# Attention with image tokens, first batch: where the image keys lie, when they are stored, and how projections are dealt out to the early steps

### What does this kernel compute?

```python
B, S, D = hidden_states.shape                      # 32, 256, 640; context 32 x 256 x 1024
text, ip_h = encoder_hidden_states[:, :end_pos], encoder_hidden_states[:, end_pos:]   # 248 and 8 tokens
q = _split_heads(hidden_states @ w_q, HEADS)
k = _split_heads(text @ w_k, HEADS)
v = _split_heads(text @ w_v, HEADS)
out_text = _merge_heads(_sdpa(q, k, v))
mask_ip = _ip_mask(bbox, B, S, hidden_states.dtype)
k_ip = _split_heads(ip_h @ w_k_ip, HEADS)
v_ip = _split_heads(ip_h @ w_v_ip, HEADS)
out_ip = _merge_heads(_sdpa(q, k_ip, v_ip, mask=mask_ip))
out = (out_text + out_ip) @ w_out + b_out + residual
```

### What was edited?

The image keys move from a buffer inside `qk` to the second slot of x's two parts, one half of the keys in each, and their DRAM copy is laid out by halves. The store to DRAM is issued in step 4 of the first batch rather than in step 2, as two DMAs. The load of the second batch's x goes from step 2 to step 5, and waits for the store, since it is split into that slot; GpSimd splits the context first and x after it. The load of the constant key rows moves from step 2 to step 1, and ScalarE's copies of them from step 3 to step 2. The wait of the third query chunk for the store is gone. The order of the projections is the same, but the table of the first batch gives the ten steps 13, 8, 13, 10, 11, 8, 10, 7, 7 and 10 blocks; before they were 10, 9, 10, 9, 12, 9, 7, 11, 9 and 11.

```diff
     WORK_FIRST = [
-        ([("q", 0, 0, 5)], [("k", 0, 0, 5)]),
-        ([("k", 0, 5, 8), ("v", 0, 0, 2)], [("v", 0, 2, 6)]),
-        ([("v", 0, 6, 8), ("q", 1, 0, 3)], [("q", 1, 3, 5), ("k", 1, 0, 3)]),
-    ] + WORK[3:]
+        ([("q", 0, 0, 5)], [("k", 0, 0, 8)]),
+        ([("v", 0, 0, 4)], [("v", 0, 4, 8)]),
+        ([("q", 1, 0, 5)], [("k", 1, 0, 8)]),
+        ([("v", 1, 0, 8)], [("q", 2, 0, 2)]),
+        ([("q", 2, 2, 5)], [("k", 2, 0, 8)]),
+        ([("v", 2, 0, 4)], [("v", 2, 4, 8)]),
+        ([("q", 3, 0, 5)], [("k", 3, 0, 5)]),
+        ([("k", 3, 5, 8)], [("v", 3, 0, 4)]),
+        ([("v", 3, 4, 8)], [("q", 4, 0, 3)]),
+        ([("q", 4, 3, 5)], [("k", 4, 0, 8)]),
+    ]
...
+    SPLITS_FIRST = [[], [], [], [("c", 0)], [("c", 1)], [("c", 2)], [("c", 3)], [("x", 0)], [("x", 1)], [("x", 2)]]
...
-    k_ip_dram = nc.dram_tensor("k_ip_dram", (P, B, CHUNKS, 2, IP), F32, kind="Internal").ap()
+    k_ip_dram = nc.dram_tensor("k_ip_dram", (2, P, B, CHUNKS, IP), F32, kind="Internal").ap()
...
+        ip_keys = [t[:, 1, :, :].rearrange("p n s -> p (n s)").rearrange("p (b c i) -> p b c i", c=CHUNKS, i=IP)
+                   for t in (xT_hi, xT_lo)]
...
-        kip = sb("kip", [P, 2, CHUNKS, 2, IP], F32R)
+        kip = sb("kip", [P, 2, 2, CHUNKS, IP], F32R)
...
-                    sp.dma_start(kip[:, odd, :, :, :].bitcast(F32), k_ip_dram[:, b, :, :, :]).then_inc(
+                    sp.dma_start(kip[:, odd, :, :, :].bitcast(F32), k_ip_dram[:, :, b, :, :].rearrange(
+                        "j p c i -> p j c i")).then_inc(
                         k_ip_loaded[odd], 16)
...
-                        if first(b) and s == 2:
+                        if first(b) and s == 1:
                             sp.wait_ge(w_split, ROWS_DVE)
                             sp.wait_ge(w_split_late, len(ROWS_POOL))
                             sp.dma_start(probsT[ROWS:P, 1, 0, :, :], key_rows).then_inc(key_rows_loaded, 16)
+                        if first(b) and s == 4:
                             sp.wait_ge(acc_free, CHUNKS)
-                            sp.dma_start(k_ip_dram, ip_keys.bitcast(F32)).then_inc(k_ip_saved, 16)
+                            for part in range(2):
+                                sp.dma_start(k_ip_dram[part], ip_keys[part].bitcast(F32)).then_inc(k_ip_saved, 16)
                         if s == (2 if first(b) else 0) and cur and not last(b):
                             sp.wait_ge(acc_full, item_number(b, ORDER[0]))
                             sp.dma_start(ctx_in[:, turn % 2, :, :], ctx_cols[b + 1]).then_inc(ctx_loaded, 16)
+                        if s == (5 if first(b) else 0) and cur and not last(b):
+                            if first(b):
+                                sp.wait_ge(k_ip_saved, 32)
+                                sp.wait_ge(k_ip_first, 2)
                             sp.dma_start(x_in[:, (turn + 1) % 2, :, :], x_cols[b + 1]).then_inc(x_loaded, 16)
...
-                        for kind, n in SPLITS[s] if cur else []:
+                        for kind, n in (SPLITS_FIRST if first(b) else SPLITS)[s] if cur else []:
...
                         if s == 2 and cur and not last(b):
+                            pool.wait_ge(ctx_loaded, 16 * (b + 2))
+                        if s == (6 if first(b) else 2) and cur and not last(b):
                             pool.wait_ge(x_loaded, 16 * (b + 2))
-                            pool.wait_ge(ctx_loaded, 16 * (b + 2))
...
-                    if first(b) and item == ("q", QK_SLOTS - 1):
-                        act.wait_ge(k_ip_saved, 16)
...
-                        if first(b) and s == 3:
+                        if first(b) and s == 2:
                             act.wait_ge(key_rows_loaded, 16)
                             for slot in range(STACKS):
                                 nc.scalar.activation(stacked[ROWS:P, slot, :, 1, :], probsT[ROWS:P, 1, 0, :, :], ACT.Copy) \
...
-                            nc.vector.tensor_copy(kip[:, 0, :, :, :], ip_keys[:, 0, :, :, :].bitcast(F32)) \
-                                .then_inc(k_ip_first, 1)
+                            for part in range(2):
+                                nc.vector.tensor_copy(kip[:, 0, part, :, :], ip_keys[part][:, 0, :, :].bitcast(F32)) \
+                                    .then_inc(k_ip_first, 1)
```

More of the change, by code:

```diff
@@ L214, in decoupled_cross_attention @@
     v_ip_dram = nc.dram_tensor("v_ip_dram", (B * IP, D), F32, kind="Internal").ap()
-    k_ip_dram = nc.dram_tensor("k_ip_dram", (P, B, CHUNKS, 2, IP), F32, kind="Internal").ap()
+    k_ip_dram = nc.dram_tensor("k_ip_dram", (2, P, B, CHUNKS, IP), F32, kind="Internal").ap()
+    assert B * IP == QB * P == S
     with ExitStack() as held:
@@ L255, in decoupled_cross_attention @@
         stacked = sb("stacked", [P, STACKS, HC, 2, S], F32R)
-        AT = (QK_SLOTS - 1) * 4 * S
-        with nc.sbuf_tensor("ip_keys", [P, AT + B * CHUNKS * 2 * IP], F32R) as room:
-            ip_keys = room[:, AT:AT + B * CHUNKS * 2 * IP].rearrange("p (b c j i) -> p b c j i", c=CHUNKS, j=2, i=IP)
         qk = sb("qk", [P, QK_SLOTS, 4, S], F32R)
@@ L433, in period @@
                             if first(b):
-                                sp.wait_ge(k_ip_saved, 16)
+                                sp.wait_ge(k_ip_saved, 32)
                             else:
@@ L653, in _ @@
                         act.wait_ge(acc_full, n + 1)
-                        nc.scalar.activation(ip_keys[:, :, n, 0, :], ip_blocks(n), ACT.Copy).then_inc(hi_done, 1)
+                        nc.scalar.activation(ip_keys[0][:, :, n, :], ip_blocks(n), ACT.Copy).then_inc(hi_done, 1)
                     else:
@@ L811, in _ @@
                         dve.wait_ge(hi_done, n + 1)
-                        nc.vector.tensor_tensor(ip_keys[:, :, n, 1, :], ip_blocks(n), ip_keys[:, :, n, 0, :].bitcast(F32),
+                        nc.vector.tensor_tensor(ip_keys[1][:, :, n, :], ip_blocks(n), ip_keys[0][:, :, n, :].bitcast(F32),
                                                 ALU.subtract).then_inc(acc_free, 1)
@@ L843, in split_lo @@
                         if c == 0 and first(b):
-                            dve.wait_ge(k_ip_first, 1)
+                            dve.wait_ge(k_ip_first, 2)
                         elif c == 0:
@@ L847, in split_lo @@
                         nc.vector.tensor_copy(qk[:, stack_slot(turn, c), 2:4, TEXT:S],
-                                              kip[:, b % 2, c, :, :].bitcast(F32)).then_inc(kip_copied, 1)
+                                              kip[:, b % 2, :, c, :].bitcast(F32)).then_inc(kip_copied, 1)
                 def period(b, turn, prev, cur):
```

### What did one profiled run look like?

How to read it: one execution, slowest core, us unless ns; L and a number is a source line. 1 busy time by engine, 2 the same in 40 slices (tenths; PEclk the granted TensorE clock), 3 DMA queues, 4 the chain that set the end, 5 groups by cost and what they waited for, 6 DMA issues and landing times.

```text
span 1999.8 us, 45712 instructions
## 1 busy us (share of the span) xinstructions
PE 1973.5 (99%) x16568; PEld 1873.2 (94%) x16568; DVE 1204.5 (60%) x3266; ACT 1207.7 (60%) x4029; POOL 668.2 (33%) x1447
## 2 busy tenths in 40 slices
PE   8899999999999999999999999999999999899999
PEld 8899999999999999999999999999999998899999
DVE  8566666666666666666666666666666666633333
ACT  7566666666676666666666666667666666311111
POOL 0333333333333333333333333333333333333332
PEclk9899999999999999999999999999999999999999
DMA  8767777776777766767777677776767768576665
GB/s 320 141 125 124 124 129 129 126 125 124 123 128 129 127 123 124 123 123 129 129 129 125 123 123 128 125 125 122 125 118 114 118 124 161 148 239 220 232 221 185
DMA packets 170161, 286.43 MB, mean 143 GB/s; under 512 B 18496, under 2 KB 122432, under 8 KB 165728
## 3 DMA queue, kind: packets, MB, share of 16 engines
q1 hardware_dynamic: 169664, 283.46, 69.9%
q10 hardware_dynamic: 288, 0.26, 0.0%
HBM read 113.93 MB, written 43.91 MB: 79 GB/s over the span
## 4 chain that ended last, share of the span: by engine, by line
PE 95%; DVE 1%; DMA 1%; issue 1%; ACT 1%; SPq 0%; ACTq 0%; DVEq 0%
PE acc L957 72%; PE scores L1064 8%; PE scoresT L1079 7%; PE pv L1047 7%; DMA stacked<-qk 1%; PE acc L986 0%; ACT scores L691 0%; DVE neg_max L865 0%; PE scoresT L1001 0%; DVE wv_lo L787 0%; DMA spare<-in_L_xattn_w_k_ip_dram 0%; PE pv L986 0%; PE scores L1001 0%; PE scores L986 0%; PE pv L1001 0%
## 5 line engine op out<-in xcount | busy, mean ns | idle before, releaser
L691 ACT ACTIVATE scores<-scores,neg_max 128x248 f32<-128x248 f32 x1280 | 564.1, 441 | 271.3 <-DVE neg_max L865 271.2
L740 ACT ACTIVATE probsT<-scoresT 128x1024 f32<-128x1024 f32 x320 | 332.3, 1039 | 186.2 <-PE scoresT L1079 186.2
L569 POOL TENSOR_TENSOR shift<-neg_max,logs 128x8 f32<-128x8 f32 x320 | 64.6, 202 | 1038.5 <-ACT logs L704 954.7
L865 DVE TENSOR_REDUCE neg_max<-scores 128x4 f32<-128x992 f32 x320 | 377.7, 1180 | 0.0
L957 PE MATMUL acc<-cT_hi,wk_lo 128*128 128x248 f32 (+1 forms) x1304 | 362.1, 278 | 0.0
L957 PE MATMUL acc<-cT_hi,wk_hi 128*128 128x248 f32 x1280 | 358.2, 280 | 0.0
L957 PE MATMUL acc<-cT_lo,wk_hi 128*128 128x248 f32 x1280 | 355.2, 278 | 0.0
L957 PE MATMUL acc<-wv_hi,cT_hi 128*128 128x320 f32 x1024 | 321.6, 314 | 0.5 <-DVE wv_lo L787 0.4
L957 PE MATMUL acc<-wv_lo,cT_hi 128*128 128x320 f32 x1024 | 317.1, 310 | 0.0
L957 PE MATMUL acc<-wv_hi,cT_lo 128*128 128x320 f32 x1024 | 317.0, 310 | 0.0
L691 ACT ACTIVATION_READ_ACCUMULATOR scores<-scores,neg_max 128x1 f32 x1280 | 264.6, 207 | 0.0
(11 more groups left out here) (129 smaller groups left out, 4107.4 us busy)
## 6 DMA issues: line engine op xcount, KB each, us to landing
stacked<-qk SPq DMA_DIRECT2D x480, 256.0 KB, 5.8
ctx_in<-in_ctx_cols_dram SPq DMA_DIRECT2D x32, 1024.0 KB, 8.5
x_in<-in_x_cols_dram SPq DMA_DIRECT2D x32, 640.0 KB, 10.1
attn_dram<-attnT SPq DMA_DIRECT2D x160, 128.0 KB, 4.1
late<-attn_dram SPq DMA_DIRECT2D x30, 640.0 KB, 7.1
late<-in_x_dram SPq DMA_DIRECT2D x30, 640.0 KB, 5.1
out_dram<-x_in SPq DMA_DIRECT2D x16, 640.0 KB, 6.1
out_dram<-ctx_in SPq DMA_DIRECT2D x15, 640.0 KB, 6.0
```

Source lines behind the costliest of these rows:

```text
L569: nc.gpsimd.tensor_tensor(shift[:, r, :, :], neg_max[:, r, :, :], logs[:, r, :, :], ALU.subtract).then_inc(shift_step, 1)
L691: ins = nc.scalar.activation(scores[:, h, 0:TEXT], scores[:, h, 0:TEXT], ACT.Exp, bias=neg_max[:, r, 0, h:h + 1], accum_out=sums[:, r, 0, ...
L740: nc.scalar.activation(probsT[:, probs_slot(g), t, :, :], scoresT[:, :, :], ACT.Exp).then_inc(probsT_done, 1)
L865: nc.vector.tensor_reduce(neg_max[:, r, 0, :], scores[:, :, 0:TEXT], AX.X, ALU.max, negate=True).then_inc(max_done, 1)
```

### What were the times without the change?

| what | value |
|---|---|
| time, median of 3 runs | 2002.84 us (2002.74 to 2004.38) |
| the profiled execution's own time | 2001.76 us |
| its span | 1999.8 us |
| TensorE matmul busy | 1973.5 us (99%) |
| VectorE, ScalarE busy | 1204.5 us (60%), 1207.7 us (60%) |
| GpSimd busy | 668.2 us (33%) |
| DMA of stacks (480 issues of 256 KB), median to landing | 5.8 us |
| x load (640 KB), context load (1024 KB), median to landing | 10.1 us, 8.5 us |

### Faster or slower?

New time over old: 0.9961, so close to no change.

| | before | after |
|---|---|---|
| time, median of 6 runs | 2003.70 us | 1995.31 us (1994.80 to 1996.69) |
| ratio | | 0.9961, 95% interval 0.9950 to 0.9972 |
| span of the profiled execution | 1999.8 us | 1992.7 us |
| TensorE matmul busy | 1973.5 us | 1970.3 us |
| start of the seventh unit's scores (first step of the second batch) | 93.40 us | 86.22 us |

The kernel is faster by 5.6 to 10.0 us (0.28 to 0.50%). The last line says where: of the 7.1 us between the two spans, 7.2 are there when the second batch begins, and the rest of the kernel neither adds nor takes. The start is that of the first score matmul in TensorE's timeline. Of the 8.4 us between the medians, the two traces thus show 7.1; the other 1.3 are in neither: the profiled execution before (2001.76 us) was faster than each of the six timed ones, and the profiled one after (1994.80 us) is the fastest of its six.

The account below looks back on a forecast made before the run. TensorE, busy 99% of the span, sets the time; removable idle and half-clock time 2.0 + 1.4 + 4.0 + 3.0 = 10.4 us, about 2 us back, net 8.5 us, giving 1994.3 us, range 1991.0 to 1999.5.

Parts of the forecast that it names:

- The second stack: First batch: store and x load moved behind it, 1.9 MB less ahead, 7 us; lands near 64 us, removing TensorE's 4.0 us wait.
- The first stack: First batch: first scores come six blocks later (44 against 38), so TensorE's wait of about 2.0 us should go.
- The term that was mis-sized: First batch: about 2 us expected back, from shorter late steps of 7 blocks and constant-row copies holding up ScalarE.
- The other side that the prediction named: Third stack queues behind the store; taking 15.8 us it lands at 79, returning 5 us wait, 3 half clock: 2002 us.
- An x load late for the second batch: Second batch: x load arriving late as well as the third stack would make the time 2006 us.

### Why was the prediction right, and which of its terms was off?

**The main cause.** In the first batch TensorE no longer waits for the stacks of query and key parts that the scores multiply, and so runs no stretch at half clock behind such a wait. Before, those waits took 6.0 us, and two stretches of TensorE's work ran at a granted clock of about 0.5 (the lower level, 1.2 of 2.4 GHz), from about 57 to 60 us and from 71.3 to 77.2 us. TensorE's waits for a stack in the kernel before (total, times, longest; 30 to 200 us), and two stretches of one microsecond behind the first of them (columns as in the stages above, the granted clock third from the end):

```profile
PE scores L1064 <- DMA stacked<-qk: 6.0, 2, 4.0
```
```profile
57.00:58.00 1.00, 1.00 (x5) 1.00 (x5) 0.55 (x2) 1.00 (x2) 0.00 (x0) 0.50 0.96 410
59.00:60.00 1.00, 1.00 (x6) 1.00 (x5) 0.06 (x1) 0.97 (x2) 0.00 (x0) 0.50 1.00 410
```

After, no stack is waited for and the granted clock is 1.00 in the whole of the first batch. The second batch begins 7.2 us earlier, the profiled span is 7.1 us shorter, and the median goes from 2003.70 to 1995.31 us.

**It takes two moves together.** With the new table alone the kernel took 2002.48 us (ratio 0.9999): TensorE reached the second stack sooner and waited 6.0 us instead of 4.0. With everything else of the change but the old table it took 1999.92 us (0.9987): the second stack was waited for 0.6 us only, but the third was issued behind the x load, which waits for the store, and in the traced execution, the longest of its eleven, landed 3.7 us late. With the old table and the x load one step later, so that the third stack goes first, it took 1997.50 us (0.9976). The reverse, the changed kernel with the x load one step earlier, took 2000.07 us (0.9987) with a wait of 2.7 us for the third stack. So the store has to be behind the second stack, and the third stack ahead of the wait for the store; the new table arranges the latter by ending the third key's projection in step 4. That the x load, too, has to be behind the second stack is not shown by a run of its own. What the new table gives beyond that is the difference between 0.9976 and 0.9961, in intervals that overlap; in the trace of that run the 1.8 us wait for the first stack is what remains, and from the first projection to the seventh unit's scores it takes 49.5 us where the changed kernel takes 47.5.

**What else the change moved.** The load of the constant rows, one step earlier in the program, was issued at 50.42 us before and at 50.28 us after, and ScalarE copied these rows from 56.95 and from 56.90 us: nothing was won there. The wait of the third query chunk for the store, now gone, does not show among ScalarE's waits in the kernel before. Neither was run alone.

**The second stack.** The prediction said that the store of the image keys (1.3 MB) and the x load (0.65 MB), moved behind it, would let it land near 64 us in place of 71.3. It landed at 65.1 us, 6.2 us earlier where 7 had been forecast, and that was enough by 1.1 us: TensorE was ready for it at 66.2. With the store alone put back ahead of it, it landed at 70.6 us, TensorE waited 4.1 us, and the kernel took 1999.88 us, which shows the store as the larger part. With the x load alone moved later in the kernel before, the landing came only to 70.4 us and the time stayed at 2002.22 us (0.9996).

**The first stack.** The prediction said that six more blocks ahead of the first scores would hide it. They do, by a margin of 0.2 us: the stack lands at 56.5 us and the first scores start at 56.7 without a wait, where TensorE had been idle about 2 us until 56.4 us. It is the table that does it: with the new table alone this wait is gone too, and with the old table and everything else of the change it is back, at 1.8 us.

**The term that was mis-sized.** The prediction summed what could be removed to 10.4 us, let 2 us come back, in the shorter late steps and where ScalarE copies the constant rows, and gave the net as 8.5 us (the sum is 8.4). From the first to the seventh unit's scores the changed kernel takes 29.5 us (56.70 to 86.22). The work in it is 13 blocks of q at 0.36 us, 24 of k at 0.345, 16 of v at 0.44, ten groups of four score matmuls at 0.48, and one group with the values at 1.0, together 25.8 us. So 3.7 us are lost there, where the term was 2. By the same count (59 blocks, 28.3 us of work, 37.0 us taken) the kernel before lost 8.7 us there, which its wait and its half clock explain. Of the 3.7 us, 1.7 are lost in the first two of the six steps and 1.0 in the two steps of 7 blocks. The largest single gap, 0.76 us before the second unit's scores, is behind ScalarE, which copies the constant rows until 59.85 us and only then starts the exponentials; the next, 0.56 us before the third unit's, is behind its exponentials. So both causes that the prediction named are there, and the term was too small.

What went away was 1.94 and 4.04 us of waits, and at half clock 1.7 us (a mean clock of 0.63 from 56.4 to 61.0 us) and 3.0 us: 10.7 us, close to the sum. In the traces the net is therefore about 7.0 us, and with the 0.1 us by which the first projection starts earlier about the 7.2 us seen at the second batch. That the medians differ by 8.4 us, almost the forecast 8.5, is in part luck: 1.3 us of it are in neither trace.

**The other side that the prediction named.** It said that the third stack, queued behind the store, could come late and take back nearly everything. In the changed kernel it is issued from 63.5 us, each copy lands within 8.0 us, the last at 72.8, and it is not waited for; TensorE's scores need it at 76.2. But the mechanism is real and close: it came up in both runs in which the x load stood ahead of that stack. Of its two halves, the late issue is the larger with the new table and the x load one step earlier: the last copy was issued 5.0 us later than in the changed kernel and took 9.1 us to land in place of 8.0. With the old table the two are about equal: against the run with the x load one step later, the last copy was issued about 1.6 us later, counted from the same start, and took 8.6 us in place of 6.6, now behind the x load. The issue was held at SyncE by a wait for the store (11.5 us in the first of these runs, 10.5 in the second). The 15.8 us that the prediction gave this stack for its transfer did not come up. The Trainium skill, "DMA: Bandwidth & Descriptors", section "Anatomy of one DMA — SWDGE (gpsimd) path", says that a semaphore wait happens on the issuing sequencer before dispatch and not in the DMA engines. The trace agrees for SyncE: with the old table it waited 10.5 us for the store, issued the x load at 70.25 us, and right behind it, at 70.62, the third stack.

An x load late for the second batch, the other half of that warning, did not come up: the x load is issued last, at 68.4 us, and none of TensorE's waits up to 200 us is behind it.

### What carries over to other kernels?

In a queue that one engine issues in program order, what counts for a copy is what was issued ahead of it, and which of those issues waits for something. Put the copy that the busiest engine needs next ahead of every wait of that queue, and bulk stores and loads that nobody needs yet behind it. Reaching a copy sooner is worth nothing while its landing stays put: it only lengthens the wait, here from 4.0 to 6.0 us.

### What did the runs show of the hardware?

The clock behind waits of nearly the same length was not the same. After about 1.8 us idle before the first stack, these are the stages of two runs with the same table, the changed kernel with the old table and then with its x load in step 6:

```profile
55.60:57.40 1.80, 0.00 (x1) 0.00 (x0) 0.00 (x0) 0.00 (x0) 0.00 (x0) 1.00 1.04 224
57.40:62.00 4.60, 4.59 (x35) 4.60 (x36) 2.00 (x6) 2.23 (x11) 1.65 (x2) 1.00 1.06 249
```
```profile
55.20:57.00 1.80, 0.00 (x1) 0.00 (x0) 0.00 (x0) 0.00 (x0) 0.00 (x0) 1.00 1.05 225
57.00:60.80 3.80, 3.77 (x20) 3.77 (x21) 1.57 (x4) 1.66 (x7) 0.86 (x2) 0.71 1.03 270
```

In the first the clock stayed at 1.00, in the second it fell, and 2.4 us idle in the run with the x load alone later left it at 1.00. In the kernel before it had fallen behind 1.9 us. Behind the waits of 2.7, 3.7, 4.0, 4.1 and 6.0 us it fell each time. A wait's cost in this kernel is therefore its length and, in some executions, up to about 3 us more (3.0 us for the 6.1 us at 0.51 in the kernel before). The Trainium skill, "TensorE: Matmul & The Clock Gate", Part 1, calls 1.2 GHz the state of an idle engine and 2.4 GHz that of a busy one. The rows agree in the two levels, about 0.5 and 1.00.

The bytes queued ahead of a copy, at the 277 GB/s that the queues had moved between 60 and 67.3 us in the kernel before, gave the change of its landing to about 1 us. All counted from the same start: the store's 1.31 MB cost the second stack 5.0 us, where 4.7 were expected, which is 262 GB/s; taking the x load alone from ahead of it brought 1.7 us where 2.4 were expected; taking both away, in the change, brought 6.0 us where 7 were. The three copies of one stack do not land together: in the changed kernel those of the second stack, issued at 53.6, 54.3 and 54.9 us, took 9.0, 9.9 and 10.2 us, so the landing is read from the last.
